# Layer 1 of a two-layer block: the order in which SyncE issues the q and k stores and the row loads

## The chip, the cores and the metric

The kernel runs on one NeuronCore of a Trainium2 chip. The metric is the device time of one execution in microseconds (us), as the median of several runs.

## The reference, cut to what matters

Two transformer-like layers run one after the other on x of shape 2 x 1024 x 256 (two batches). Layer 0 is softmax attention and a mixture of experts with top 2. Layer 1 is a squared-score attention and four rounds of a 16-expert mixture. The change lies in the attention of layer 1:

```python
q = (hidden_states @ Wq.T).reshape(b, t, H, D)      # H = 16 heads of D = 16
k = (hidden_states @ Wk.T).reshape(b, t, H, D)
v = (hidden_states @ Wv.T).reshape(b, t, H, D)
q = _feature_map(q, gamma, beta)                    # layer norm per head
k = _feature_map(k, gamma, beta)
q = q * D ** (-0.5)
attn = jnp.einsum('bqhd,bkhd->bhqk', q, k) ** 2
attn = jnp.where(mask, attn, 0.0)                   # causal
o = jnp.einsum('bhqk,bkhd->bqhd', attn, v)
z = jnp.sum(attn, axis=-1)
o = o / (jnp.swapaxes(z, 1, 2)[..., None] + EPS)
```

## The kernel before, in words

All five engines have their own instruction stream, written out by hand, and are tied by semaphores. SyncE (SP) issues DMAs only, one after the other, and whatever it waits for holds back all DMAs that are written behind it.

**Projection of layer 1** (`project_columns`, once per batch, both batches before any attention). After transposes (L2045) and modulation (L1488, L1492), TensorE computes q and k with features on the partitions in eight units, `UNIT_PARTS`: half c = 0 or 1 of the 256 features, q or k, and half h of the 1024 tokens, in the order (c0 q h0), (c0 q h1), (c0 k h0), (c0 k h1), and the same for c1. They are numbered n = 0 to 7 here. Each unit is six matmuls (L1935) into PSUM bank n modulo 4. ScalarE then writes the rounded high part to a staging tile (L1197, `STGR`) and the square to another tile (L1201; its name in the trace is ON, which lies in the same place). VectorE writes the low part to STGR (L1498). TensorE sums the squares by head (L2052), two units behind: unit n's sum stands behind the product of unit n + 2, and the last three sums come together after unit 7. Then come the v products (L1935 with WH, WL as the moving side), in two parts with transposed sums (L2077) and a VectorE chain (L1504 to L1512) between them.

**The staging tile.** STGR has one part for q and one for k, each holding one half c for all tokens, high and low. So the units of half c1 can be written only when the store of half c0 has landed, and the units of batch 1, c0, only when the store of batch 0, c1, has landed. ScalarE waits for this at L1197, on `stg_out`.

**The stores and the row loads, on SP.** `staged_out(1, b, c, what)` (L866) waits until VectorE has written the second unit of that half and stores 1 MB to `qk_mem` in device memory (L868). `stacked_rows(1, b, c, what)` (L871) waits for that store's landing and loads the rows of one half back into the tiles Q, KA and KB (L878), in the stacked form which the exact product needs (high, high and low next to each other on 16 partitions each). It is six DMAs of 256 KB for q and six for k (three to KA, three to KB): twelve DMAs, 3 MB, for one half of one batch. I call these twelve **a set of rows**. They are set (b, c): (0,0), (0,1), (1,0), (1,1). A destination half must be zeroed by GpSimd before (`q_zero`, L1072), and for batch 1 the attention of batch 0 on that half must be through its scores (`st_done`, L890).

**Attention of layer 1** (`attend`) runs over eight groups g of four heads each: g = 0 to 3 are batch 0, 4 to 7 batch 1. TensorE's scores (L2131) need set (0,0) at g = 0, set (0,1) at g = 2, set (1,0) at g = 4 and set (1,1) at g = 6 (`qk_rows`, L2103). The PV products (L2143), squares (L1227 on ScalarE, L1597 and L1598 on VectorE) and masks (L999 on GpSimd) follow. After it comes the expert part, which takes the last 787 us of the span.

Of the kernel before, what the change touches and what calls it, by code (L numbers as in the profile page):

```python
# [17 lines left out]
B = 2  # L18
# [48 lines left out]
def adaln_kernel(nc, x, cT0, wmod0, wqkv0, bqkv0, wo0, bo0, wg, w1, w3, w2,  # L67
                 cT1, wmod1, wqkv1, wo1, gamma, beta, gw1, ew1, consts, out):
    ctx = ExitStack()
    with ctx:  # L70
        def sem(name):
            return ctx.enter_context(nc.semaphore(name))
# [314 lines left out]
        q_zero = sem("q_zero")  # L387
# [209 lines left out]
        for L, b in ATTENTIONS:  # L597
# [13 lines left out]
            for st in STEPS[L]:  # L611
# [23 lines left out]
                elif st[0] == "st":  # L635
                    st_done.plan(key)
                    reader = p_dve if on_vector(L, st) else p_act
                    reader.plan(key)
                    p_mask.plan(key)
                    _, g, k, j = st  # L640
                    banks = plan.choose(wide if k < 4 else narrow)
                    take(key, banks, reader, key)
# [8 lines left out]
                elif st[0] == "pv":  # L651
                    pv_done.plan(key)
                    _, g, k, c = st
                    since = max(plan.done[("st", g, k, 3)], plan.done.get(("evac", g - 1, c), 0.0) if k == 0 else 0.0)
                    plan.done[st] = plan.products((4,), 0.05 + 0.00205 * (512 * (c + 1) - max(k * P, 512 * c)), since)
# [37 lines left out]
            b = B - 1 if L else b  # L693
# [91 lines left out]
        def _(sp):  # L785
# [80 lines left out]
            def staged_out(L, b, c, what):  # L866
                stg_lo.wait(sp, (L, b, c, what, 1))
                sp.dma_start(qk_mem[b, c, "qk".index(what)],  # L868
                             STGR[:, "qk".index(what), :, :].bitcast(F32)).then_inc(stg_out[what].sem, 16)

            def stacked_rows(L, b, c, what):  # L871

                stg_out[what].wait(sp, (L, b, c))
                src = qk_mem[b, c, "qk".index(what)].rearrange("(p h d) n s -> h n d p s", p=4, h=2)
                for h in range(2):
                    dst = (Q if what == "q" else K[h])[STK * h:STK * h + 3 * HD, 4 * c:4 * c + 4, :].bitcast(F32)
                    for r, n in ((0, 0), (1, 0), (2, 1)) if what == "q" else ((0, 0), (1, 1), (2, 0)):
                        sp.dma_start(dst[HD * r:HD * r + HD], src[h, n]).then_inc(qk_rows[c].sem, 16)  # L878

            for c in range(2):  # L880
                staged_out(1, 0, c, "q")
                staged_out(1, 0, c, "k")
                sp.wait_ge(q_zero, c + 1)
                stacked_rows(1, 0, c, "q")
                stacked_rows(1, 0, c, "k")
            for c in range(2):
                staged_out(1, 1, c, "q")
                staged_out(1, 1, c, "k")
            for c in range(2):
                st_done.wait(sp, (1, 0, "st", 2 * c + 1, TB - 1, 3))  # L890
                stacked_rows(1, 1, c, "q")
# [28 lines left out]
        def _(pool):  # L920
# [59 lines left out]
            def mask(L, b):  # L980

                for st in STEPS[L]:
                    if st[0] == "move":
                        t = st[1]
                        pv_done.wait(pool, (L, 0, "pv", NQ - 1, t, 1))
                        if t == 0:
                            v_ready.wait(pool, (L, 1, TB - 1))
                        pool.tensor_copy(V[:, t, :, 0:HD], v_kept(t))
                        pool.tensor_copy(V[:, t, :, HD:HD + 1], RK[1][:, t, 1, :, None]).then_inc(v_moved.sem, 1)
                    if st[0] == "add":  # L990
                        gated.wait(pool, (L, 0, st[1]))
                        pool.tensor_tensor(X[:, st[1], :], X[:, st[1], :], GT2[:, st[1] % 2, :], ALU.add).then_inc(x_new.sem, 1)
                    if st[0] != "st":
                        continue
                    _, g, k, j = st
                    key = (L, b) + st
                    (p_dve if on_vector(L, st) else p_act).wait(pool, key)
                    diag = PR[:, k % 2, j, k * P:(k + 1) * P]
                    pool.affine_select(out=diag, in_=diag, compare_op=ALU.is_ge, fill=0.0, base=0,  # L999
                                       pattern=[[1, P]], channel_multiplier=-1).then_inc(p_mask.sem, 1)  # L1000
                b = B - 1 if L else b
                for t in range(TB):

                    gated.wait(pool, (L, b, t))
                    tile = X[:, b * TB + t, :]
                    pool.tensor_tensor(tile, tile, GT2[:, t % 2, :], ALU.add).then_inc(x_new.sem, 1)
# [1398 lines left out]
```

## Time and profile before

| | us |
|---|---|
| median of 3 runs | 2128.54 |
| lowest and highest | 2128.52, 2129.89 |
| the profiled execution | 2129.07 |
| its span | 2127.2 |
| TensorE busy, share of the span | 86% |
| TensorE busy from 990 to 1100 us | 68.65 of 110 |
| TensorE busy from 1340 to 2127 us | 763.08 of 787 |

The span is the time from the first to the last instruction of the profiled execution; all starts below count from the span's start. "Idle before" is the time in which an engine stood still ahead of a group, with the engine or DMA that ended it. The chain of waits follows the end of the program back, at each step to what released it. A landing is the time from a DMA's issue until its completion is seen. The granted clock of TensorE is given as a share of its full speed: 1.0 is 2.4 GHz, 0.5 is 1.2 GHz.

### The profile page before, as it was taken

To read this page: it belongs to the slowest core of one execution; us is meant where nothing else is said; L and a number is where in the kernel's file an instruction comes from. 1 tells how busy PE (TensorE), PEld (TensorE's weight loads), DVE (VectorE), ACT (ScalarE), POOL (GpSimd) and SP (SyncE) were. 2 spreads that over 40 slices of the span, in tenths; PEclk is the share of its full clock that TensorE was granted. 3 is DMA by queue.
4 is the path that set the end of the run, shared out by engine and by line. 5 is a ranking of instruction groups with operands and counts; after the bars stand their busy time and mean duration, and the time that the engine had idled before them with its cause. 6 is when DMAs were issued, how large, how long until landed. Compare 5 with 4: busy or idle time off the path is not lost.

```text
span 2127.2 us, 30519 instructions
## 1 busy us (share of the span) xinstructions
PE 1837.0 (86%) x9786; PEld 1356.4 (64%) x9786; DVE 1278.3 (60%) x3055; ACT 633.1 (30%) x1126; POOL 559.0 (26%) x847
## 2 busy tenths in 40 slices
PE   4799878997189999972759997899999999999998
PEld 3655465545179889961434444588778877887886
DVE  7777257754623333348335556866676676667668
ACT  2446543564222222235326664300100020001000
POOL 5312351224636454024004443300001001100000
PEclk8889997997589999995979998899999999999999
DMA  9100000002323332021944501000000000000001
GB/s 364 56 3 2 2 1 2 2 4 67 124 84 118 100 101 67 31 90 42 172 105 54 66 1 45 20 30 20 20 20 30 20 11 30 20 30 12 29 10 40
DMA packets 62357, 108.85 MB, mean 51 GB/s; under 512 B 7444, under 2 KB 41750, under 8 KB 61208
## 3 DMA queue, kind: packets, MB, share of 16 engines
q1 hardware_dynamic: 55992, 82.32, 14.6%
q0 software_dynamic: 6240, 24.91, 3.7%
q8 instruction: 73, 1.20, 0.2%
q14 instruction: 52, 0.43, 0.1%
HBM read 69.33 MB, written 37.88 MB: 50 GB/s over the span
## 4 chain that ended last, share of the span: by engine, by line
PE 74%; DVE 14%; DMA 4%; issue 3%; ACT 3%; POOL 2%; SPq 0%; POOLq 0%; DVEq 0%; ACTq 0%
PE PS L1935 49%; PE PS L2131 7%; PE PS L2143 6%; PE PS L1977 4%; DMA qk_mem<-STGR 3%; POOL slot_mem L1036 2%; DVE MP L1522 1%; PE PS L2234 1%; DVE AC L1868 1%; ACT PR L1227 1%; PE PS L2028 1%; PE PS L1946 1%; PE PS L1981 1%; ACT KA L1158 1%; PE PS L2153 1%
## 5 line engine op out<-in xcount | busy, mean ns | idle before, releaser
L1868 DVE SCALAR_TENSOR_TENSOR AC<-PS,WP,AC 128x256 f32<-128x256 f32 x896 | 392.5, 479 | 204.8 <-PE PS L1935 199.6
L1935 PE MATMUL PS<-EH,XH 128*128 128x512 f32 x1024 | 410.0, 400 | 0.3
L1935 PE MATMUL PS<-EH,XL 128*128 128x512 f32 x1024 | 404.7, 395 | 0.0
L1935 PE MATMUL PS<-EL,XH 128*128 128x512 f32 x1024 | 404.4, 395 | 0.0
L1227 ACT ACTIVATE PR<-PS 128x1024 f32<-128x1024 f32 (+4 forms) x448 | 271.7, 653 | 204.3 <-PE PS L2131 202.5
L999 POOL TENSOR_SCALAR_AFFINE_SELECT PR<-PR 128x128 f32<-128x128 f32 x512 | 147.9, 294 | 448.9 <-ACT PR L1227 391.5
L1084 POOL TENSOR_TENSOR EL<-ER,EH 128x1024 fp32r<-128x1024 f32 x32 | 77.4, 2419 | 638.9 <-ACT EH L1318 638.9
L1522 DVE TENSOR_REDUCE MP<-PS 128x1 f32<-128x512 f32 (+3 forms) x384 | 196.4, 552 | 63.2 <-PE PS L1977 45.4
L1935 PEld LDWEIGHTS PS<-EH,XH 128*128 128x128 f32 x1024 | 193.0, 189 | 45.5 <-DVE AC L1868 2.0
L1935 PEld LDWEIGHTS PS<-EH,XL 128*128 128x128 f32 x1024 | 193.0, 188 | 45.4
L1935 PEld LDWEIGHTS PS<-EL,XH 128*128 128x128 f32 x1024 | 193.2, 189 | 42.3
L1318 ACT ACTIVATE EH<-ER 128x1024 fp32r<-128x1024 f32 x32 | 34.0, 1061 | 535.4 <-PE PS L1935 535.4
L1935 PE MATMUL PS<-WB,XTH 128*128 x624 | 182.6, 374 | 2.2 <-DVE XTL L1763 1.1
L2143 PE MATMUL PS<-PR,V 128*17 128x512 f32 (+3 forms) x1536 | 156.7, 495 | 3.2 <-POOL PR L999 3.2
L2131 PE MATMUL PS<-Q,KA 128*128 128x512 f32 (+3 forms) x384 | 131.1, 397 | 6.2 <-DVE PR L1598 4.9
L2131 PE MATMUL PS<-Q,KB 128*128 128x512 f32 (+3 forms) x384 | 126.9, 386 | 7.8 <-ACT PR L1227 5.9
L2131 PEld LDWEIGHTS PS<-Q,KA 128*128 128x128 f32 x384 | 65.0, 191 | 104.0 <-ACT PR L1227 57.0
L1935 PEld LDWEIGHTS PS<-WB,XTH 128*128 128x128 f32 x624 | 113.7, 189 | 18.0 <-issue 2.8
L1935 PE MATMUL PS<-WB,XTL 128*128 x312 | 114.7, 368 | 0.0
L1772 DVE TENSOR_TENSOR GG<-PS,SI 128x512 f32<-128x512 f32 x78 | 48.7, 625 | 100.7 <-PE PS L1935 100.7
L1935 PE MATMUL PS<-WB,HH 128*128 x546 | 103.1, 289 | 5.3 <-issue 3.6
L2131 PEld LDWEIGHTS PS<-Q,KB 128*128 128x128 f32 x384 | 65.9, 192 | 40.2 <-ACT PR L1227 24.6
(317 smaller groups left out, 2813.5 us busy)
## 6 DMA issues: line engine op xcount, KB each, us to landing
slot_mem<-OT SPq DMA_DIRECT2D x68, 256.0 KB, 3.2
ER<-in_ew SPq DMA_DIRECT2D x64, 256.0 KB, 2.8
R<-in_w POOLq DMA_DIRECT2D x12, 896.0 KB, 5.1
qk_mem<-STGR SPq DMA_DIRECT2D x8, 1024.0 KB, 15.3
Q<-qk_mem SPq DMA_DIRECT2D x24, 256.0 KB, 10.1
RW<-in_w POOLq DMA_DIRECT2D x6, 896.0 KB, 5.8
XT<-slot_mem SPq DMA_DIRECT2D x39, 128.0 KB, 2.0
slot_mem<-YO SPq DMA_DIRECT2D x39, 128.0 KB, 1.7
```

What stands on the lines that cost most here:

```text
L999: pool.affine_select(out=diag, in_=diag, compare_op=ALU.is_ge, fill=0.0, base=0, pattern=[[1, P]], channel_multiplier=-1).then_inc(p_mask. ...
L1036: pool.indirect_dma_start(slot_mem[:, :], bass.IndirectOffsetOnAxis(ap=IX[:, c, t:t + 1], axis=0), HF[:, t, :], None).then_inc(scattered, 16)
L1084: pool.tensor_tensor(EL[:, par, :, :, :], ER[:, par, :, :, :], EH[:, par, :, :, :].bitcast(F32), ALU.subtract).then_inc(er_lo, 1)
L1227: act.activation(PR[:, k % 2, j, k * P:S], src, ACT.Exp if L == 0 else ACT.Square, scale=1.0 if L else 0.25).then_inc(p_act.sem, 1)
L1318: act.activation(EH[:, par, :, :, :], ER[:, par, :, :, :], ACT.Copy).then_inc(er_hi, 1)
L1522: dve.tensor_reduce(MP[:, j, i, c:c + 1], PS[:, bank[key], 0:w], AX_X, ALU.max).then_inc(max_red.sem, 1)
L1772: dve.tensor_tensor(GG[:, c0:c0 + w], PS[:, 2 * h + 1, 0:w], SI[:, c0:c0 + w], ALU.mult).then_inc(up_gate, 1)
L1868: dve.scalar_tensor_tensor(out=acc, in0=PS[:, 2 + t % 4, e * D:(e + 1) * D], scalar=weights[:, t, e:e + 1], in1=acc, op0=ALU.mult, op1=ALU ...
L1935: ins = pe.matmul(out_, a, w, start=first and n == 0, stop=last and n == len(pairs) - 1, skip_group_check=True)
L1977: ins = pe.matmul(PS[:, to, 0:w], Q[:, pair, i * P:(i + 1) * P], keys[:, pair, c0:c0 + w], start=True, stop=not last, skip_group_check=True)
L2131: ins = pe.matmul(PS[:, to, lo - 512 * c:512], keys[:, pair, k * P:(k + 1) * P], Q[:, pair, lo:hi], start=True, stop=True)
L2143: ins = pe.matmul(PS[32 * j:32 * j + HD + 1, 4 + c, lo - 512 * c:512], V[:, k, 4 * (g % NQ) + j, :], PR[:, k % 2, j, lo:hi], start=k == 0, ...
```

## The change

SP's order in the projection of layer 1. Before: store q and k of (batch 0, c0), set of rows (0,0), store q and k of (batch 0, c1), set (0,1), four stores of batch 1, then sets (1,0) and (1,1). Now a batch's four stores all stand together: four stores of batch 0, set (0,0), four stores of batch 1, set (0,1), then as before. The wait for the zeroing, which stood ahead of each of the first two sets, stands once, for both halves, ahead of the first store. Nothing else is edited, and no DMA is added or removed.

```diff
-            for c in range(2):
-                staged_out(1, 0, c, "q")
-                staged_out(1, 0, c, "k")
-                sp.wait_ge(q_zero, c + 1)
-                stacked_rows(1, 0, c, "q")
-                stacked_rows(1, 0, c, "k")
-            for c in range(2):
-                staged_out(1, 1, c, "q")
-                staged_out(1, 1, c, "k")
+            sp.wait_ge(q_zero, 2)
+            for b in range(B):
+                for c in range(2):
+                    staged_out(1, b, c, "q")
+                    staged_out(1, b, c, "k")
+                stacked_rows(1, 0, b, "q")
+                stacked_rows(1, 0, b, "k")
             for c in range(2):
                 st_done.wait(sp, (1, 0, "st", 2 * c + 1, TB - 1, 3))
                 stacked_rows(1, 1, c, "q")
```

The order of SP before, from the first store of layer 1 on. `qk_mem<-STGR` is a store, the twelve DMAs to Q, KA and KB are one set of rows, and what SP waits for ahead of a DMA stands in brackets:

```order
L868 DMA qk_mem<-STGR 128x2048 [waits stg_lo] x2
L878 DMA Q<-qk_mem 16x4x1024 [waits stg_out_q,q_zero]
L878 DMA Q<-qk_mem 16x4x1024 x5
L878 DMA KA<-qk_mem 16x4x1024 [waits stg_out_k]
L878 DMA KA<-qk_mem 16x4x1024 x2
L878 DMA KB<-qk_mem 16x4x1024 x3
L868 DMA qk_mem<-STGR 128x2048 [waits stg_lo] x2
```

Behind these rows stood a second set, (0,1), and then the four stores of batch 1.

The order of SP now, from the same place on:

```order
L868 DMA qk_mem<-STGR 128x2048 [waits stg_lo,q_zero]
L868 DMA qk_mem<-STGR 128x2048 [waits stg_lo] x3
L878 DMA Q<-qk_mem 16x4x1024 [waits stg_out_q]
L878 DMA Q<-qk_mem 16x4x1024 x5
L878 DMA KA<-qk_mem 16x4x1024 [waits stg_out_k]
L878 DMA KA<-qk_mem 16x4x1024 x2
L878 DMA KB<-qk_mem 16x4x1024 x3
L868 DMA qk_mem<-STGR 128x2048 [waits stg_lo] x4
```

Two stores moved ahead of set (0,0), and the four stores of batch 1 moved ahead of set (0,1). The other engines' streams are the same as before.

## Rows read from the trace of the kernel before

**Rows 1.** Chain of waits, 1020 to 1101 us: start, duration, engine or DMA, line
```profile
1022.22 25.69 DMA qk_mem<-STGR
...
1050.36 1.62 PE PS L1935 x6
...
1054.10 25.31 DMA qk_mem<-STGR
...
1080.82 1.92 PE PS L2052 x2
1082.73 2.85 PE PS L1935 x6
...
1088.39 3.07 PE PS L1935 x24
...
1100.18 0.75 PE PS L2131 x2
```

**Rows 2.** Who waited for whom, 985 to 1260 us: total, times, longest
```profile
ACT STGR L1197 <- DMA qk_mem<-STGR: 30.7, 3, 26.2
```

**Rows 3.** SP's issues in order of time: start, time until the last is issued
```profile
1010.23 4.25 SPq L868 DMA_DIRECT2D qk_mem<-STGR  x2
1014.58 3.91 SPq L878 DMA_DIRECT2D Q<-qk_mem  x6
...
1022.22 2.56 SPq L868 DMA_DIRECT2D qk_mem<-STGR  x2
1047.98 2.66 SPq L878 DMA_DIRECT2D Q<-qk_mem  x6
...
1054.10 33.92 SPq L868 DMA_DIRECT2D qk_mem<-STGR  x4
1146.18 2.67 SPq L878 DMA_DIRECT2D Q<-qk_mem  x6
```

**Rows 4.** Single stores issued at 1010.23, 1014.15 and 1022.22 us: size, landing
```profile
qk_mem<-STGR SPq DMA_DIRECT2D x1, 1024.0 KB, 3.9
...
qk_mem<-STGR SPq DMA_DIRECT2D x1, 1024.0 KB, 5.4
...
qk_mem<-STGR SPq DMA_DIRECT2D x1, 1024.0 KB, 25.7
```

**Rows 5.** Table by stretch: busy time per engine, PEclk, DMA share, GB/s
```profile
1024.00:1028.00 4.00, 4.00 (x27) 3.04 (x25) 1.63 (x2) 1.59 (x4) 0.00 (x0) 1.00 1.04 119
...
1076.00:1080.00 4.00, 0.00 (x0) 0.00 (x0) 0.00 (x0) 0.50 (x1) 0.00 (x0) 0.50 1.00 421
```

**Rows 6.** ScalarE in order of time, batch 1: last modulation, units 0 and 4
```profile
1042.42 1.35 ACT L1189 ACTIVATE HTR<-PR 128x512 fp32r<-128x512 f32 x2 [1.56 <-DVE PR L1488]
1048.00 0.69 ACT L1197 ACTIVATE STGR<-PS,BC 128x512 fp32r<-128x512 f32 x1 [4.22 <-DMA qk_mem<-STGR]
...
1079.50 0.69 ACT L1197 ACTIVATE STGR<-PS,BC 128x512 fp32r<-128x512 f32 x1 [26.23 <-DMA qk_mem<-STGR]
```

**Rows 7.** TensorE in order of time: batch 0 after unit 7, batch 1
```profile
1022.26 2.76 PE L2052 MATMUL PS<-ON,BLK 128*32 128x512 f32 x6
1024.95 0.39 PE L1935 MATMUL PS<-WH,HTR 128*128 128x256 f32 x1
...
1049.31 1.05 PE L2052 MATMUL PS<-ON,BLK 128*32 128x512 f32 x2 [1.70 <-ACT ON L1201]
...
1059.28 0.40 PE L1935 MATMUL PS<-HTR,WH 128*128 128x512 f32 x1
```

**Rows 8.** Chain of waits, first scores of g = 1, 2 and 3
```profile
1123.28 0.67 PE PS L2131 x2
...
1147.03 0.68 PE PS L2131 x2
...
1170.79 0.67 PE PS L2131 x2
```

**Rows 9.** GpSimd in order of time: zeroing of both halves of Q
```profile
986.26 6.99 POOL L1072 MEMSET Q<- 128x4096 f32 x2 [6.79 <-DVE GT L1808]
```

## The prediction, made before the changed kernel was run

> **What bounds the kernel now.** I read the page first: TensorE is busy 86% of the span, and the last 787 us (the experts) are nearly all matmuls, so nothing that SP does in layer 1's attention can move that part except by starting it earlier. Then I read the chain of waits around the edit. Between 1022 and 1080 us the chain is almost only two waits for a DMA of line 868, a store of the staging tile: 25.69 us from 1022.22, and 25.31 us from 1054.10 [rows 1]. The list of waits names the waiter, ScalarE at L1197, 30.7 us in all, the longest 26.2 [rows 2]. Why does a 1 MB store take so long? The two first stores land after 3.9 and 5.4 us, the third after 25.7 [rows 4]. The difference is what stands ahead of it in SP's queue: the twelve loads of set (0,0), issued from 1014.58 on [rows 3]. While a set drains, the DMA engines are fully busy at only 119 GB/s, and when it is through, the stores behind it move at 421 GB/s [rows 5]. So the loads are slow, the stores are fast, and the stores land behind the loads issued before them. The staging tile must be stored before ScalarE may fill it again, and TensorE waits for ScalarE.
>
> **The waits that cost.** Half c1 of batch 0 is stored behind set (0,0), and ScalarE's first unit of batch 1 waits for it until 1048.00, 4.22 us [rows 6]. Half c0 of batch 1 is stored behind set (0,1), and unit 4 of batch 1 waits until 1079.50, 26.23 us [rows 6]. TensorE ends unit 6 at 1059.28 + 0.40 = 1059.68 [rows 7] and stands still until 1080.82 [rows 1]: 21.14 us. In the stall its granted clock falls to 0.50 [rows 5], so that what follows is slow as well: the sum of unit 4 takes 1.92 us [rows 1] where one at full clock took 1.05 [rows 7], and unit 7's product 2.85 against 1.62 [rows 1].
>
> **The change, part by part.** It removes nothing; it moves two stores past set (0,0) and four stores past set (0,1).
>
> *The zeroing wait.* It now stands before the first store, for both halves. GpSimd is through at 986.26 + 6.99 = 993.25 [rows 9], and the first store goes at 1010.23 [rows 3]. It costs nothing, with 17 us of room; without that room all eight stores would stand behind it.
>
> *The stores of batch 0, c1.* The q store is issued as soon as its data is there and lands after about 3.9 us instead of 25.7 [rows 4]. The k store still goes close to 1024.45, as SP had it there already (1022.22 plus 2.56, less the 0.33 of one issue [rows 3]), because its data is only ready then. With loads issued right behind it I give it 5.4 us [rows 4]: landed by 1029.9. Batch 1's unit 0 needs q at 1043.8 and unit 2 needs k after that, so both waits go, with 14 us to spare.
>
> *Batch 1, units 0 to 6.* ScalarE starts unit 0 when its last modulation is out, 1042.42 + 1.35 = 1043.8 [rows 6], instead of 1048.00. Not all of these 4.2 us reach TensorE, which had worked ahead: it stood still only 1.70 us, until 1049.31 [rows 7]. That is what goes, and unit 6 ends at 1059.68 - 1.70 = 1058.0. The q store of batch 1, c0, is ready to issue near 1048, and SP is free, having issued set (0,0) much earlier.
>
> *Set (0,0) and the store behind it.* This is the term that decides. The set now goes from 1024.8 on, 10.2 us later than before, since SP comes to it only behind the k store of c1. The store of batch 1, c0, lands behind it. Two rows bound how long that takes. In the first cycle before, a k store went into an empty queue at 1014.15 (1010.23 + 4.25, less 0.33), the set followed, and the q store behind it landed at 1022.22 + 25.69 = 1047.9 [rows 1, 3]: 33.75 us for 1 + 3 + 1 MB. In the second cycle the same bytes took from 1047.9 to 1054.10 + 25.31 = 1079.4 [rows 1], 31.5 us, the k store following without a gap. The new case is like the first: the queue runs empty ahead of the k store, because the q store is long down. So I take 33.75 us: 1024.45 + 33.75 = 1058.2. The other end is 1024.45 + 31.5 = 1056.0. The k store of that half follows about 2.6 us later (1 MB at 421 GB/s [rows 5] is 2.5 us), at 1060.8.
>
> *What is late next.* ScalarE's unit 4 starts at 1058.3 instead of 1079.50. TensorE's sum of unit 4 starts 1.32 us later (1080.82 [rows 1] less 1079.50 [rows 6]), at 1059.6, a stall of 1.6 us in place of 21.14. A stall of 1.70 us ahead of 1049.31 left the next sum at 1.05 us [rows 7], so I take full clock: the sum 1.0, unit 7's product 1.62 [rows 1], then from the end of unit 7 to the first v product as in batch 0, 1024.95 - 1022.26 = 2.7 us [rows 7]. The v products start at 1059.6 + 1.0 + 1.6 + 2.7 = 1064.9, against 1088.39 [rows 1]: 23.5 us earlier. If the store lands at 1056.0 or sooner, the limit is TensorE's own end of unit 6 at 1058.0, and the v products start at 1058.0 + 1.0 + 1.6 + 2.7 = 1063.3, 25.1 us earlier. More than that the change can't give here, save what the clock adds.
>
> *From the v products to the scores.* Before it took 1100.18 - 1088.39 = 11.8 us [rows 1], with a VectorE chain between two parts that nothing of the change touches. The second part may meet the clock at either level; the same 24 matmuls took up to 0.3 us more in batch 0. I charge 0.3: the scores start at 1077.0, and the gain is 23.2.
>
> *Set (0,1).* It is moved behind the four stores of batch 1. Unit 7 reaches ScalarE at about 1062.3, and its k store follows some 2.1 us later, at 1064.4. The set is issued from there on, and with the 31.5 us of the second cycle as a bound, which holds two stores besides, it has landed by 1096. It is needed at g = 2, 46.85 us after the first scores (1147.03 - 1100.18 [rows 1, 8]): at 1123.9. The cover is 28 us of scores and PV products of g = 0 and 1, and its price is nothing. Does it slow down what it now runs beside, which is the v products and g = 0? The nearest row is g = 2 of before, which ran with set (1,0) in flight, issued from 1146.18 [rows 3]: it took 1170.79 - 1147.03 = 23.76 us, and g = 1 with no DMA at all took 23.75 [rows 8]. So nothing; I keep 1 us as the bad end. Sets (1,0) and (1,1) wait for scores and slide along with them.
>
> **A rule for the rate.** The set drains at 119 GB/s [rows 5], each of its DMAs going to 16 partitions. The Trainium skill ("SBUF — State Buffer", Door 1: The DMA port swizzle) says that bandwidth into SBUF hangs on how many of 16 ports the partitions reach, and gives 104 to 109 GB/s for partitions 0 to 15; by that an estimate for 3.15 MB is 29 us where the row's rate gives 26.5, and the sum would gain some 2.4 us less. The same skill's "DMA: Bandwidth & Descriptors", Anatomy of one DMA, puts a transfer at 2.0 us plus bytes over 436 GB/s; by that a set would be an estimate of 9 us, no store would ever have waited for one, and the result would be the 25.1 us limit. The row decides against both; it lies near the first.
>
> **The sum.** 1.7 us of the first wait, 21.14 - 1.6 = 19.5 us of the second, and about 2.3 us at full instead of half clock (0.9 in the sum, 1.2 in the product, 0.2 behind them), less 0.3: 23.2 us. The span becomes 2127.2 - 23.2 = 2104.0, the profiled execution 2129.07 - 23.2 = 2105.9, and the median, which stood 0.53 below it, **2105.3 us**. A difference of 0.2% (4.3 us) is about what a measurement of this kernel can tell from none.
>
> **The rivals.**
>
> *The store goes down sooner* (the set drains faster beside fewer stores, or the store passes some loads). For it: the second cycle is 2.2 us shorter than the first. Against: 25.7 us behind a set in one cycle and 25.31 in the other. It would give TensorE's own limit, 2128.54 - 25.1 = 2103.4 us.
>
> *The clock falls all the same, or the set is slower.* If the remaining stall, with the short waits around it, is enough to halve the clock, the sum, the product and what follows take the 2.3 us more that they took before; if a set takes 2.4 us more, the landing moves by as much. Either gives 2107.6 to 2107.7, both 2110. For it: the clock did halve in the 21 us stall. Against: it did not around the 1.70 us one [rows 7].
>
> *The gain is given back before the experts*, by a transfer or wait that doesn't slide. I found none that isn't tied to the attention's own progress; SP issues nothing between the last store at about 1088 and 1146.18 [rows 3]. It would end near 2128.
>
> *Slower: set (0,1) comes too late for g = 2.* SP works in order, so the set stands behind four stores, and the last of them behind unit 7 of batch 1, which itself waits for the store behind set (0,0). If that chain runs late, every us past the 28 us of cover is paid in full, and from 28 + 23 = 51 us on the kernel is slower than before: the set would have to be issued at 1115 instead of 1064. With 60 us lateness it would be 2137 us. Against it: each link is a wait for one store behind one set, and one such took 25.7 us at most.
>
> *The edit does nothing*: if ScalarE's wait were really for something other than the stores. Against it, the stall ends within 0.1 us of the landing in both cycles [rows 1, 6].
>
> **How the numbers follow.** Forecast as worked out, 2105.3, with 2103.5 to 2107 around it: 0.72. Store down sooner: 0.10. Clock or slower set: 0.10. Smaller gain, 5 to 18 us, by something I don't see: 0.02. Given back or nothing done: 0.03. Slower: 0.03. The range for 8 in 10 takes in both neighbouring cases up to their bounds and 1 us for runs and for the clock elsewhere: 2101.5 to 2109.5. Faster by over 0.2%: 0.94; within: 0.03; slower: 0.03.
>
> **What the profile of the changed kernel would show.** ScalarE's unit 0 of batch 1 starts near 1043.8 without a DMA wait. One wait for a store is left, at unit 4, ending near 1058, and TensorE stands still 1 to 2 us there, with a granted clock of 1.0 after it. The v products of batch 1 start near 1065 and the first scores near 1077. Set (0,1) is issued near 1064, and TensorE doesn't wait ahead of g = 2, near 1124. From there on all rows stand some 23 us earlier with equal lengths. I am wrong if set (0,0) takes much more than 27 us, if TensorE idles for a DMA at g = 2, or if the stretch from the first scores to the end is longer than the 1027 us that it was.

## The result and the profile after

The changed kernel takes 2109.86 us (median of 4 runs, 2106.98 to 2113.4), the kernel before on the same chip 2129.22 us (2128.52 to 2130.44). The ratio is 0.9909, with a 95% interval from 0.9892 to 0.9926: 19.4 us faster, where 23.2 us and a range of 2101.5 to 2109.5 were forecast. The time lies 0.4 us above the range. The profiled execution of the changed kernel was the slowest of its four, 2113.4 us with a span of 2111.6 us.

The order of the transfers is what the diff says. SP's issues now (start, time until the last is issued), answering to [rows 3]:

```profile
1010.86 14.49 SPq L868 DMA_DIRECT2D qk_mem<-STGR  x4
1025.39 4.42 SPq L878 DMA_DIRECT2D Q<-qk_mem  x6
...
1047.93 19.50 SPq L868 DMA_DIRECT2D qk_mem<-STGR  x4
1067.47 3.89 SPq L878 DMA_DIRECT2D Q<-qk_mem  x6
...
1127.03 2.65 SPq L878 DMA_DIRECT2D Q<-qk_mem  x6
```

Who waited for whom, 985 to 1240 us, the only line with a store in it, answering to [rows 2]:

```profile
ACT STGR L1195 <- DMA qk_mem<-STGR: 8.4, 1, 8.4
```

One wait of 8.4 us is left of three with 30.7 us. The chain of waits through the projection of batch 1, answering to [rows 1]:

```profile
1047.93 11.44 DMA qk_mem<-STGR
1060.04 0.69 ACT ON L1199
1060.77 1.72 PE PS L2050 x2
1062.49 2.50 PE PS L1933 x6
1064.99 2.69 PE PS L2050 x6
1067.68 3.06 PE PS L1933 x24
...
1079.46 0.74 PE PS L2129 x2
```

The store takes 11.44 us instead of 25.31, and the first scores start at 1079.46 instead of 1100.18. TensorE in order of time around the wait that is left, answering to [rows 7] (the lines lie two lower, as the change is two lines shorter):

```profile
1047.10 1.04 PE L2050 MATMUL PS<-ON,BLK 128*32 128x512 f32 x2
...
1057.07 0.39 PE L1933 MATMUL PS<-HTR,WH 128*128 128x512 f32 x1
1060.77 1.72 PE L2050 MATMUL PS<-ON,BLK 128*32 128x512 f32 x2 [3.31 <-ACT ON L1199]
```

The sum of unit 0 starts without waiting, the first stall is gone. The second is 3.31 us instead of 21.14, and the sum behind it took 1.72 us, so its clock was not full.

To compare profiles I cut the span at three instructions: SP's first store of layer 1, ScalarE's first square of the attention, and SP's load of WM1, which is issued when the last scores are done. This gives four stretches: ahead of the first store, to the first squares (here the change acts), through the attention's scores, and the rest. In us, of the first profile each:

| | ahead | to first squares | attention | rest | span |
|---|---|---|---|---|---|
| before | 1010.23 | 90.72 | 196.94 | 829.31 | 2127.2 |
| changed | 1010.86 | 69.37 | 200.94 | 830.43 | 2111.6 |

The stretch that the change was made for is 21.35 us shorter. The attention, which was to slide along unchanged, is 4.0 us longer, and the rest 1.1 us. These are single executions; the next section has a second one of each kernel.

### The profile page after: what moved, and what is told of

It is laid out like the page before. It is cut to its first block, busy times and chain, and to the rows that moved or that the text cites. A ratio compares the mean times of both kernels' runs of the same rounds, so it can differ in the third digit from the quotient of the medians.

```text
span 2111.6 us, 30518 instructions
## 1 busy us (share of the span) xinstructions
PE 1838.7 (87%) x9786; PEld 1355.5 (64%) x9786; DVE 1279.0 (61%) x3055; ACT 633.0 (30%) x1126; POOL 558.5 (26%) x847
## 4 chain that ended last, share of the span: by engine, by line
PE 76%; DVE 14%; issue 3%; ACT 3%; POOL 2%; DMA 2%; SPq 0%; POOLq 0%; DVEq 0%; ACTq 0%
PE PS L1933 50%; PE PS L2129 7%; PE PS L2141 6%; PE PS L1975 4%; POOL slot_mem L1034 2%; DVE MP L1520 2%; PE PS L2232 1%; DVE AC L1866 1%; ACT PR L1225 1%; PE PS L2026 1%; PE PS L1944 1%; PE PS L1979 1%; ACT KA L1156 1%; PE PS L2151 1%; PE PS L1959 1%
## 5 line engine op out<-in xcount | busy, mean ns | idle before, releaser
L1595 DVE COPY PR<-PS 128x1024 f32<-128x1024 f32 (+3 forms) x64 | 48.4, 757 | 73.1 <-PE PS L2129 73.0
```

Source lines behind the costliest of these rows:

```text
L1595: link(dve.tensor_copy(dst, src))
```

## The experiments

Five questions were open: does the forecast's mechanism hold, in which of its two halves does the gain lie, why is the attention longer, what is left of the wait, and are the loads slow for the reason that the port rule in the prediction gives?

### The changed kernel and the kernel before, once more

No edit, for a second profile of each. Changed:

> The changed kernel once more, for a second profile and more times. Theory A (clock): what the forecast lacks is a stall of 3.3 instead of 1.6 us at unit 4, after which the granted clock was at half, and further half-speed stretches during the attention whose places differ from run to run. Then the store of batch 1, c0, q again lands about 34 us after the k store of batch 0, c1, was issued, the stretch from the first scores to the last ones (201.7 us in the first profile, 197.7 before) is again longer than 197.7 only by what stretches at half clock explain, and these lie elsewhere. Rival B (traffic): set (0,1), now in flight beside the v products and g = 0, slows them each time; then g = 0 takes 24.7 us again and the clock's places don't matter. Time by both: 2107 to 2113 us.

It took 2108.47 us (2107.93 to 2110.69), ratio 0.9903 [0.9887, 0.992]. The store waited for landed after 9.54 us, TensorE's stall at unit 4 was 1.42 us, and the sum behind it ran at full clock:

```profile
1059.94 1.04 PE L2050 MATMUL PS<-ON,BLK 128*32 128x512 f32 x2 [1.42 <-ACT ON L1199]
1062.51 2.76 PE L2050 MATMUL PS<-ON,BLK 128*32 128x512 f32 x6
```

Those are TensorE's rows in order of time. So the 3.31 us stall and the half clock behind it in the first profile are one case, 1.42 us and full clock another, of the same program. To the first squares it took 66.81 us. This second median, 2108.47 us, lies inside the range of the forecast.

The kernel before:

> The kernel before once more, for a second profile of the stretch from the first scores to the last (first scores 1100.95, SP's next load 1297.89: 196.9 us), which is 2 to 4 us longer in the changed kernel's two profiles and in two of its variants. Theory A (the clock's half-speed stretches fall in a place that depends on where the standing still ahead of the scores ends): g = 0 at 23.0 us again, as the lead-in is the same. Rival: it is chance, and g = 0 comes out at 24.6 us here.

This single execution took 2122.97 us. Cut as above: 1006.02, 89.52, 196.93, 828.83. The attention has the same length as in the first profile to 0.01 us; most of the 6 us by which this execution was shorter lie ahead of the first store, 4.2 of them. That is how much work that no edit here touches can move from one execution to the next. So differences of a few us between single profiles prove nothing by themselves; what counts below is where they lie.

### Which half of the change gains

Only batch 0's c1 stores moved ahead, both sets ahead of batch 1's stores:

```diff
+            sp.wait_ge(q_zero, 2)
             staged_out(1, 0, 0, "q")
             staged_out(1, 0, 0, "k")
+            staged_out(1, 0, 1, "q")
+            staged_out(1, 0, 1, "k")
             stacked_rows(1, 0, 0, "q")
             stacked_rows(1, 0, 0, "k")
-            staged_out(1, 0, 1, "q")
-            staged_out(1, 0, 1, "k")
             stacked_rows(1, 0, 1, "q")
             stacked_rows(1, 0, 1, "k")
```

> Only the first half of the change: batch 0's four stores stand together, then sets (0,0) and (0,1), then batch 1's stores. If the gain comes from batch 1's first store being ahead of set (0,1), this kernel has none of it: the store lands behind two sets, at about 1025 + 34 + 27 = 1086 us, unit 4 of batch 1 waits until then instead of 1079.5, and the time is some 5 us above the kernel before, about 2134 us. Rival: if moving the c1 stores is what pays, it gains the first wait's 1.7 to 4 us, about 2126 us.

2135.03 us (9 runs, 2131.31 to 2139.15), ratio 1.0023 [1.0013, 1.0034]. ScalarE's wait at unit 4 grew from 26.23 to 31.31 us:

```profile
1087.62 0.69 ACT L1201 ACTIVATE STGR<-PS,BC 128x512 fp32r<-128x512 f32 x1 [31.31 <-DMA qk_mem<-STGR]
```

This is ScalarE in order of time. To the first squares it is 93.94 us, 3.2 more than before. This half alone costs.

Only batch 1's stores moved ahead of set (0,1) (the wait for the zeroing stands ahead of the first store here too, as in the changed kernel):

```diff
             stacked_rows(1, 0, 0, "q")
             stacked_rows(1, 0, 0, "k")
             staged_out(1, 0, 1, "q")
             staged_out(1, 0, 1, "k")
-            stacked_rows(1, 0, 1, "q")
-            stacked_rows(1, 0, 1, "k")
             staged_out(1, 1, 0, "q")
             staged_out(1, 1, 0, "k")
             staged_out(1, 1, 1, "q")
             staged_out(1, 1, 1, "k")
+            stacked_rows(1, 0, 1, "q")
+            stacked_rows(1, 0, 1, "k")
```

> Only the second half of the change: the order of before up to batch 0's c1 stores (behind set (0,0)), then batch 1's four stores, then set (0,1). The c1 q store lands near 1048 as before, so unit 0 of batch 1 waits 4.2 us and TensorE 1.7 us. But the queue is then empty: batch 1's q store lands some 4 us after its data is ready, near 1056, before TensorE is through with unit 6 at 1059.7. Expected: no stall at unit 4, full clock, v products at 1065.0, a gain of about 23 us, 2106 us, 2 to 4 us faster than the changed kernel. Rival: if both moves are needed, it is slower than the changed kernel by the 1.7 us and lies at 2111 to 2114 us.

2108.23 us (2106.64 to 2110.5), ratio 0.9897 [0.9881, 0.9914]. ScalarE in order of time:

```profile
1046.76 0.69 ACT L1201 ACTIVATE STGR<-PS,BC 128x512 fp32r<-128x512 f32 x1 [5.31 <-DMA qk_mem<-STGR]
...
1054.88 0.69 ACT L1201 ACTIVATE STGR<-PS,BC 128x512 fp32r<-128x512 f32 x1 [1.30 <-PE PS L1939]
```

The first wait stands as before, and unit 4 waits for no store. To the first squares it is 68.81 us, between the changed kernel's 66.81 and 69.37. So the whole gain lies in one move, batch 1's stores ahead of set (0,1). It was to be 2 to 4 us faster than the changed kernel and is the same within the intervals: the expectation missed. TensorE's first stall, 2.75 us here, left the clock at half for the sum of unit 0 and part of the product behind it (the chain of waits):

```profile
1048.08 1.64 PE PS L2056 x2
1049.71 2.56 PE PS L1939 x6
1052.27 0.98 PE PS L2056 x2
```

### Is it the traffic that lengthens the attention?

Set (0,1) left out; its count in `qk_rows` is set to nothing so that g = 2 doesn't wait:

```diff
-                stacked_rows(1, 0, b, "q")
-                stacked_rows(1, 0, b, "k")
+                if b == 0:
+                    stacked_rows(1, 0, b, "q")
+                    stacked_rows(1, 0, b, "k")
...
-                    qk_rows[c].plan((L, b), 16 * 12)
+                    qk_rows[c].plan((L, b), 0 if (b, c) == (0, 1) else 16 * 12)
```

> The changed kernel without set (0,1): its twelve loads are left out and the scores of g = 2 and 3 read zeros and old rows, so part of the computation is not done. TensorE's, ScalarE's and VectorE's instructions are the same. Theory A (clock): nothing is gained, 2107 to 2113 us, g = 0 takes 23.1 us where the clock is full and more where it is not. Rival B (traffic): g = 0 and the v products run as before, 1.6 us or more is gained at g = 0, and the time falls to 2104 to 2108 us.

2106.05 us (2104.8 to 2108.91), ratio 0.9887 [0.9871, 0.9904]: its interval overlaps that of the changed kernel. By the median alone the rival (2104 to 2108 us) would have it, not theory A (2107 to 2113 us). But the two theories differ in what they say of g = 0, and there the trace decides. The length of g = 0, from its first square to that of g = 1, was 24.60 us, as in both profiles of the changed kernel (24.60 each), where both of the kernel before have 23.02 and 23.04. Here are the tables by stretch around that place, in the kernel without the set, and in the changed kernel (the last three columns are clock, DMA share, GB/s):

```profile
1081.00:1085.00 4.00, 3.19 (x14) 1.50 (x18) 2.20 (x3) 2.48 (x3) 1.34 (x5) 0.71 0.00 0
```

```profile
1085.00:1089.00 4.00, 4.00 (x20) 1.04 (x18) 2.18 (x2) 0.92 (x1) 1.00 (x4) 0.59 1.03 116
```

With no DMA in flight at all the clock falls in the same place, to 0.71 on average over 4 us. The PV products of this place take 2.95 us in the changed kernel and 2.91 without the set, 1.91 before, where the clock was full. In order of time, without the set and before:

```profile
1084.03 2.91 PE L2142 MATMUL PS<-PR,V 128*17 128x512 f32 x16
```

```profile
1106.35 1.91 PE L2143 MATMUL PS<-PR,V 128*17 128x512 f32 x16
```

The traffic is not the cause; the clock is.

The second piece is g = 4, the group in which batch 0's output products are mixed in: 31.64 and 31.61 us before, 34.04 in the changed kernel's first profile, 31.98 in its second, 32.53 without the set. In the first profile of the changed kernel, and in the kernel before at the same work:

```profile
1180.00:1184.00 4.00, 3.02 (x10) 2.49 (x11) 1.84 (x3) 1.85 (x3) 1.33 (x5) 0.56 1.07 120
1184.00:1188.00 4.00, 4.00 (x21) 1.26 (x19) 2.43 (x4) 1.19 (x2) 0.47 (x2) 0.59 1.04 118
```

```profile
1200.00:1204.00 4.00, 3.66 (x26) 2.21 (x30) 1.89 (x3) 2.13 (x4) 1.63 (x6) 1.00 1.04 117
1204.00:1208.00 4.00, 4.00 (x36) 2.32 (x28) 2.23 (x5) 2.41 (x4) 1.54 (x5) 1.00 1.08 119
```

Set (1,1) is in flight in both, and only the clock differs.

### What is left of the wait

Set (0,0) split, its q loads ahead of the c1 stores and its k loads behind them:

```diff
             staged_out(1, 0, 0, "k")
+            stacked_rows(1, 0, 0, "q")
             staged_out(1, 0, 1, "q")
             staged_out(1, 0, 1, "k")
-            stacked_rows(1, 0, 0, "q")
             stacked_rows(1, 0, 0, "k")
```

> The changed kernel with set (0,0) split around the c1 stores: its six q loads behind the c0 stores as before, its six k loads behind the c1 stores. Half a set takes some 13 us, so the q loads are through by about 1031, the c1 stores land by 1034 and the k loads by 1047, as batch 1's q store becomes ready. By the theory that a store lands behind the loads issued ahead of it, ScalarE waits for no store at all; the v products of batch 1 start at TensorE's own limit, some 17 us after unit 0's product: 1064 to 1065. Gain over the changed kernel 0 to 3 us, 2106 to 2109 us. Rival: if the remaining wait isn't set by loads in the queue, unit 4 waits as before.

2102.53 us (2099.19 to 2104.88), ratio 0.9872 [0.9854, 0.9889]. That is below the 2106 to 2109 us expected. No wait for a store is in its list of waits. To the first squares it took 66.19 us, which is only 0.6 us less than the changed kernel's better profile: batch 1's first twelve products took 5.28 us there, against 2.97 to 3.00 at full clock. The attention took 197.63 us, with g = 0 at 23.03 us, while set (0,1) was in flight beside it. That is once more no cost of traffic. Its median is lower by more than this stretch explains; part of the difference lies ahead of the first store (1008.98 us), where nothing was edited.

### Why the loads are slow

A set drained at 119 GB/s [rows 5] while the stores went at 421. The prediction weighed a rule of the Trainium skill ("SBUF — State Buffer", Door 1: The DMA port swizzle): bandwidth into SBUF hangs on how many of the 16 ports the partitions reach. Each load writes 16 neighbouring partitions, the high, high and low rows one under the other. The contraction over partitions doesn't care in which order they stand, as long as q and k agree, so the rows can be spread. Step 3, in the order of before:

```diff
-                        sp.dma_start(dst[HD * r:HD * r + HD], src[h, n]).then_inc(qk_rows[c].sem, 16)
+                        sp.dma_start(dst[r:3 * HD:3], src[h, n]).then_inc(qk_rows[c].sem, 16)
```

> The kernel before, its order of stores and sets unchanged, with the stacked rows interleaved: row r of feature d goes to partition 3*d + r instead of 16*r + d, for q and k alike, so the products are the same sums in another order. Same twelve loads of 256 KB, same bytes, same descriptors of 4 KB; only the 16 partitions that one load writes lie 3 apart. Theory R (the loads are slow because their 16 neighbouring partitions share few ways into SBUF): a set drains at about twice the 119 GB/s, in 13 to 15 us, the c1 stores land before 1036, batch 1's q store by 1054, both waits of ScalarE go and the time is 2106 to 2110 us with the old order. Rival (the rate is set by reading, by the 4 KB descriptors or by the loads' number): a set takes 27 us as before, and the time stays at 2129 us.

2121.88 us (12 runs, 2119.12 to 2127.99), ratio 0.9969 [0.9958, 0.9979]. The table by stretch while set (0,0) drained:

```profile
1024.00:1028.00 4.00, 2.42 (x24) 2.17 (x22) 1.51 (x2) 0.00 (x0) 0.00 (x0) 1.00 1.07 141
```

141 GB/s is neither the old 119 nor twice that. The wait at unit 4 was 21.23 us. My expectation missed, since I had not counted how the 16 partitions fall on the ports. With the changed order:

> The changed kernel with the same interleaving. Theory R: set (0,0), issued at 1025, is through by 1040, no wait for a store is left, and the time is that of TensorE's own limit, the same as the old order with interleaving, 2106 to 2109 us: then the order of transfers is worth nothing once the loads are fast. Rival: nothing changes against the changed kernel, 2109 us, with the wait at unit 4.

2103.28 us (2098.92 to 2106.77), ratio 0.9879 [0.9862, 0.9895]; 64.40 us to the first squares, the wait at unit 4 down to 3.48 us on ScalarE and nothing on TensorE. It is faster than the 2106 to 2109 us expected. The equality with the old order that I expected isn't there, because the loads had not become fast enough.

Step 4, which puts two of the 16 partitions on each of eight ports by the map of the Trainium skill ("SBUF — State Buffer", Door 1: The DMA port swizzle):

```diff
-                    dst = (Q if what == "q" else K[h])[STK * h:STK * h + 3 * HD, 4 * c:4 * c + 4, :].bitcast(F32)
+                    dst = (Q if what == "q" else K[h])[STK * h:STK * h + 4 * HD, 4 * c:4 * c + 4, :].bitcast(F32)
...
-                        sp.dma_start(dst[HD * r:HD * r + HD], src[h, n]).then_inc(qk_rows[c].sem, 16)
+                        sp.dma_start(dst[r:4 * HD:4], src[h, n]).then_inc(qk_rows[c].sem, 16)
```

> The order of before with row r of feature d on partition 4*d + r, up to partition 63 and 127, instead of 3*d + r in the earlier interleaving (whose set drained at about 142 GB/s instead of 119). The 16 partitions of a load, counted by the port map that the Trainium skill gives (SBUF, Door 1), lie on 4 ports in the old layout, on 8 but up to three deep with step 3, and on 8 with two each at step 4. Theory R: the rate is set by the fullest port, so a set drains at 210 to 240 GB/s, in 13 to 15 us, unit 4 of batch 1 waits for no store or only a little, and the time is 2104 to 2110 us with the old order. Rival (reading or the 4 KB descriptors set it): 119 to 145 GB/s, unit 4 waits until about 1070, 2120 us or more.

2104.36 us (2103.22 to 2105.4), ratio 0.9872 [0.9849, 0.9896], **with the old order**. The same table while set (0,0) drains:

```profile
1024.00:1028.00 4.00, 4.00 (x25) 2.72 (x24) 1.96 (x2) 2.13 (x5) 0.00 (x0) 1.00 1.04 211
1028.00:1032.00 4.00, 1.24 (x14) 0.99 (x12) 2.66 (x5) 0.00 (x0) 0.00 (x0) 0.91 1.05 213
```

211 to 213 GB/s, 1.8 times the rate of neighbouring partitions, with the same bytes, the same twelve loads and the same source. The c1 q store lands after 13.3 us instead of 25.7, ScalarE waits once, for 4.8 us, and TensorE not at all between unit 1 and unit 7. So what limits a set at 119 GB/s is which partitions a load writes: reading, the source's layout and the number of loads were not touched. The order of the three rates is the one that the port map gives; their size is not quite. If the port that gets most partitions (4, 3 and 2 of the 16) alone set the rate, an estimate from 119 would be 159 and 238 GB/s, and 141 and 211 to 213 were measured. And with the changed order:

> The changed order with the same step of 4. Theory R: no wait for a store is left, from the first store to the first scores 64 us as with step 3, and the time is that of the old order with step 4 within 3 us, 2102 to 2106 us. Rival: as the changed kernel, 2109 us.

2101.65 us (2099.24 to 2103.68), ratio 0.9864 [0.9841, 0.9888], the lowest median here, though its interval overlaps those of the split set, of step 3 in the changed order and of step 4 in the old one, with 62.91 us to the first squares. The old order with the same step takes 3.4 us more there (66.33), but that isn't the order's doing. The second part of batch 1's v products, 24 equal matmuls, ran at full clock in the changed order and at half in the old one, behind the same wait. TensorE in order of time and then the chain of waits, the changed order with step 4:

```profile
1064.72 0.39 PE L1933 MATMUL PS<-WH,HTR 128*128 128x256 f32 x1 [2.96 <-DVE VR L1510]
1064.72 3.14 PE PS L1933 x24
```

and the old order with step 4:

```profile
1070.34 0.58 PE L1935 MATMUL PS<-WH,HTR 128*128 128x256 f32 x1 [2.96 <-DVE VR L1512]
1070.34 5.49 PE PS L1935 x24
```

That is 2.35 us, and the same part in batch 0 took 4.63 against 5.49. With fast loads nothing of a gain by the order is left to see.

### Holding the clock

Eleven matmuls whose result is not used, while TensorE waits for the VectorE chain between the two parts of the v products, in both batches:

```diff
                         ins.then_inc(sums_tr.sem, 1)
+                        stg_lo.wait(pe, (L, b) + UNIT_PARTS[6])
+                        for _ in range(11):
+                            pe.matmul(PS[:, 2, :], WH[:, 1, 2 * D:2 * D + P], HTT[0][:, 0, 0:512], start=True, stop=True,
+                                      skip_group_check=True)
```

> The changed kernel with eleven extra matmuls (128x512, their result is not used) between the transposed sums (L2075) and the second part of the v products, in each batch, where TensorE otherwise stands still for 3 us and its clock falls to half. If the lost part of the forecast is clock (half-speed stretches in the second part of the v products and in g = 0), the clock stays full there: the second part takes some 3 us instead of 4.6 to 5.2, in both batches, and g = 0 takes 23.0 instead of 24.6. Gain up to 2 + 2 + 1.6 us: 2103 to 2106 us. Rival: if these stretches don't come from the standing still ahead of them, the time stays at 2109 us or grows by what the extra matmuls outlast the VectorE chain.

2105.73 us (2104.44 to 2109.38), ratio 0.9896 [0.9881, 0.9911]: not separable from the changed kernel. In the chain of waits the second part of the v products is down to 3.13 us in batch 0 and 3.15 in batch 1 (4.45 and 4.64 in the changed kernel's first profile), and g = 0 is 23.02 us. But TensorE then came to unit 4 earlier, and the wait for the store behind set (0,0) took it back:

```profile
1057.56 1.91 PE L2050 MATMUL PS<-ON,BLK 128*32 128x512 f32 x2 [4.62 <-ACT ON L1199]
```

That is TensorE in order of time: 4.62 us, and half clock behind it. To the first squares it took 68.06 us. So I combined the extra matmuls with step 4:

> The changed order with step 4 and the eleven extra matmuls ahead of the second part of the v products in each batch. With the changed order alone the extra matmuls brought unit 6 forward, and the wait for the store behind set (0,0) took most of it back (4.6 us of standing still at unit 4). With fast loads that wait is gone: from the first store to the first scores some 4 us less than the 64.4 us of the step-3 kernel, 60 to 61 us, and the time 2099 to 2103 us, the fastest. Rival: if the extra matmuls gain nothing themselves, it equals the kernel without them.

2103.54 us (2100.76 to 2104.6), ratio 0.9866 [0.9842, 0.9891], 63.55 us to the first squares: no gain over step 4 alone, against what I expected. The second part of batch 0's v products ended earlier (TensorE's next transposes start 24.5 us behind the first store instead of 26.0), but batch 1's sum of unit 0 stood at 36.9 us instead of 36.2: the clock was at half in the first products of batch 1 instead. The half-speed stretch had moved, not gone.

Five kernels have no wait for a store left that TensorE feels. Their times to the first squares differ by up to 3.4 us, and three pieces of equal work on TensorE account for it (chain of waits, us):

| | batch 0, second part of v | batch 1, first twelve products | batch 1, second part of v | to first squares |
|---|---|---|---|---|
| changed, step 4 | 4.63 | 3.00 | 3.14 | 62.91 |
| changed, step 4, extra matmuls | 3.13 | 5.14 | 3.15 | 63.55 |
| changed, step 3 | 4.63 | 2.98 | 4.65 | 64.40 |
| split set | 4.37 | 5.28 | 4.42 | 66.19 |
| old order, step 4 | 5.49 | 2.97 | 5.49 | 66.33 |

Taking the first row and adding the differences of the three pieces gives 63.56, 64.40, 66.21 and 66.09 us for the others, within 0.24 us of what was measured. So once TensorE waits for no store, this stretch is the same in each of them up to the clock.

## Why the prediction was wrong, point by point

All stretches as cut above, us:

| | ahead | to first squares | attention | of it g = 0 | of it g = 4 | rest |
|---|---|---|---|---|---|---|
| before, two profiles | 1010.23, 1006.02 | 90.72, 89.52 | 196.94, 196.93 | 23.02, 23.04 | 31.64, 31.61 | 829.3, 828.8 |
| changed, two profiles | 1010.86, 1011.00 | 69.37, 66.81 | 200.94, 198.94 | 24.60, 24.60 | 34.04, 31.98 | 830.4, 829.9 |
| only batch 1's stores | 1009.00 | 68.81 | 201.10 | 24.61 | 34.06 | 829.8 |
| only batch 0's c1 stores | 1015.08 | 93.94 | 198.46 | 23.05 | 33.13 | 830.0 |
| without set (0,1) | 1010.89 | 67.15 | 199.57 | 24.60 | 32.53 | 829.5 |
| old order, step 3 | 1007.96 | 82.65 | 199.52 | 24.64 | 32.56 | 829.7 |
| split set | 1008.98 | 66.19 | 197.63 | 23.03 | 32.24 | 829.8 |
| changed, step 3 | 1009.34 | 64.40 | 196.97 | 23.01 | 31.60 | 830.2 |
| old order, step 4 | 1010.77 | 66.33 | 196.93 | 23.01 | 31.58 | 829.6 |
| changed, step 4 | 1006.23 | 62.91 | 198.40 | 24.44 | 31.59 | 829.9 |
| changed, extra matmuls | 1007.34 | 68.06 | 197.29 | 23.02 | 31.92 | 830.1 |
| changed, step 4, extra matmuls | 1011.47 | 63.55 | 198.08 | 23.02 | 32.70 | 829.4 |

The gain, by the means of the two profiles each, is 22.0 us to the first squares (90.1 less 68.1), where 23.2 were forecast for the whole kernel; the attention takes 3.0 us back. That leaves 19.0, next to the 19.4 of the medians. So of the nearly 4 us that are missing, most lie in the attention.

- **What bounds the stretch** was right: ScalarE's two waits for stores behind sets of slow loads. Two interventions show it from either side: with batch 1's stores behind two sets the wait at unit 4 grew to 31.31 us, and with fast loads in the old order it shrank from 26.23 to 4.8 us, of which TensorE felt nothing.
- **The zeroing wait** cost nothing, as said: the first store went 0.63 us later than before, within what this place moves without an edit.
- **Batch 1's unit 0** was right: it started without a DMA wait, the sum of unit 0 at 1047.10.
- **Set (0,0) and the store behind it** was right to about a microsecond. Forecast 33.75 us from the k store's issue to the landing, 1058.2. In the first profile the landing is at 1047.93 + 11.44 = 1059.4, with a k store issued at about 1025.0 (1010.86 + 14.49, less 0.33), which is 34.4 us. In the second it is 33.4 us.
- **What is late next** was right in one profile and short in the other. I forecast a stall of 1.6 us and full clock. The second profile shows 1.42 us and 1.04 us for the sum; the first shows 3.31 us and 1.72 us for the sum, 2.50 us for the product. Half of the 1.9 us between the two stalls is the landing, counted from the first store (1.0 us later in the first profile), and half is TensorE, which ended unit 6 there 0.9 us sooner, as batch 0's second part of v took 4.45 us instead of 5.49. The rival "the clock falls all the same" came true in the first profile; the stretch is 2.6 us longer there than in the second. From the forecast, 67.5 us were to pass to the first squares (90.7 - 23.2); the mean of the two is 68.1.
- **Set (0,1) hidden behind g = 0 and 1** was right. It was issued at 1067.47, and TensorE didn't wait at g = 2. Leaving it out altogether left g = 0 as it was.
- **"From there on all rows stand some 23 us earlier with equal lengths" is the step that failed.** The attention took 200.94 and 198.94 us instead of 196.94. 1.6 us of it lie in g = 0 in both profiles, 2.4 and 0.3 in g = 4, both where the granted clock was lower than before. The prediction had named this as a sign of being wrong: from the first scores to the end it took 1032.1 and 1029.6 us, where it was 1027. The sum held no term for the clock behind the first scores: its charge of 0.3 us covered the v products only, the 1 us at the bad end of set (0,1) was kept for traffic, and the harm came from the clock.
- **The 0.3 us itself** rests on a wrong reading: in the first profile before, the second part of v ran from 1031.79 to 1037.27 in batch 0, 5.48 us, and took 4.65 in batch 1, 0.8 us apart. In the changed kernel batch 1's took 4.64 both times, so the charge wasn't called on.
- **The range** was too narrow at its upper end for this, and also for what is not of the change: the stretch ahead of the first store, which no edit touches, moved between 1006.0 and 1015.1 us in the profiles tabled here. The 1 us that I allowed for runs and for the clock elsewhere was a ninth of that. On which side of the upper end the median falls is then partly luck: the first median lies 0.4 us outside the range, the second, of the same program, 1.0 us inside. The missing term in the attention is not luck, as g = 0 was 1.6 us longer in both profiles.
- **The rule for the rate** had no part in the sum. Its estimate of 9 us for a set takes a formula that the Trainium skill ("DMA: Bandwidth & Descriptors", Anatomy of one DMA) gives for DMAs that GpSimd issues, and these are SP's; the rate of 119 GB/s gives 26.5 us, as the prediction said.
- **The sign** was right, and so is the side of the rivals: "slower because set (0,1) comes late" and "given back before the experts" had no part in it.

What stays open: why g = 0 has its half-speed stretch in the changed kernel each time and in the kernel before neither time. It isn't the traffic, and it isn't the order as such, since the old order with step 3 has it as well and the changed order with step 3 doesn't. Nor is it a half-speed stretch just ahead of it: with the changed order and step 4 the v products ran at full clock, and g = 0 still took 24.44 us. In all six profiles with the long g = 0 TensorE's rows ahead of the slow matmuls are those of the others, with no wait longer than 0.81 us. With one or two profiles of each kernel I can't tell a rule from chance, and the extra matmuls show that removing one such stretch may only bring it up elsewhere.

## What to carry to other kernels

When a store that frees a buffer stands in the same queue behind large loads that nobody needs soon, issue the stores first; count for each move what is queued behind it, since here half of the change alone (two stores ahead, two sets then back to back) made it slower. Before reordering around a slow transfer, ask why it is slow: spreading the rows over partitions 4 apart gave the old order 24.7 us, where the new order without it gave 19.4 and 21.1. And when a stall of 20 us goes, a few of the saved microseconds may be lost again to the clock somewhere behind it: give the range room for that, and before calling a difference of 3 us an effect of the edit, compare equal pieces of TensorE's work.

## What the runs showed of the hardware

- Loads of 16 neighbouring partitions drained at 119 GB/s, of 16 partitions 3 apart at 141, and 4 apart at 211 to 213, with the same bytes and the same number of loads. The Trainium skill ("SBUF — State Buffer", Door 1: The DMA port swizzle) gives the port as bits 4 to 2 and bit 6 of the partition number. By that map neighbours lie four deep on 4 ports, step 3 up to three deep on 8, step 4 two deep on 8. The rates rise in that order; 119 is above the 104 to 109 GB/s that the same section of the Trainium skill gives for partitions 0 to 15, and 213 is near its 218 for eight ports. The measured rates are the ones to go by.
- TensorE's granted clock was at 1.2 GHz behind stalls of 2.75 us, 3.31 us and 4.62 us, and at 2.4 GHz behind stalls of 1.42 and 1.70 us. The length of the stall alone doesn't decide: behind the same wait of 3.10 us batch 0's second part of v took 5.48 us in one profile of the kernel before and 3.13 in the other, and behind 2.96 us batch 1's took 3.14 and 5.49 in two kernels. And the clock also fell within g = 0 with no wait longer than 0.81 us ahead of it there, in five kernels, and not in others with the same instructions on TensorE.
- The stretch through the attention took 196.93 to 196.97 us in the four profiles in which g = 0 and g = 4 had the lengths of before (two of the kernel before, one each of the changed order with step 3 and the old order with step 4): without half-speed stretches its length is exact to 0.04 us.
